# The first pair of heads in layers 0 and 2 of a four-layer kernel: put in place by one-hot products instead of through memory

**Profile.** How to read it: one execution, slowest core, us unless ns; L and a number is a source line. 1 busy time by engine, 2 the same in 40 slices (tenths; PEclk the granted TensorE clock), 3 DMA queues, 4 the chain that set the end, 5 groups by cost and what they waited for, 6 DMA issues and landing times. The chain is left out here.

```text
span 914.1 us, 13439 instructions; the slowest of 8 cores (902.4 to 914.1 us)
## 1 busy us (share of the span) xinstructions
PE 825.6 (90%) x4415; PEld 609.0 (67%) x4415; DVE 635.7 (70%) x1401; ACT 439.1 (48%) x949; POOL 442.0 (48%) x436
## 2 busy tenths in 40 slices
PE   4889999997989999999999999999896779978975
PEld 3655555665757877787787787778674666655554
DVE  4667879655678696786959778695676265658656
ACT  3435445544355563655547465564554133426434
POOL 1245556665767465575556656553404241315331
PEclk9899999998999999999999999999897979989998
DMA  6723443402542314223222422322100764452010
GB/s 164 193 96 110 123 117 94 127 24 57 149 127 62 115 50 124 82 71 95 89 83 80 127 81 68 95 93 70 47 1 9 228 237 147 145 173 71 1 36 12
DMA packets 45991, 88.44 MB, mean 97 GB/s; under 512 B 7009, under 2 KB 7777, under 8 KB 45826
## 3 DMA queue, kind: packets, MB, share of 16 engines
q1 hardware_dynamic: 40578, 74.56, 26.9%
q10 hardware_dynamic: 5344, 13.01, 5.2%
HBM read 77.66 MB, written 12.91 MB: 99 GB/s over the span
## 5 line engine op out<-in xcount | busy, mean ns | idle before, releaser
L2121 POOL TENSOR_TENSOR mix_pieces_low<-ring,mix_pieces_high 128x512 fp32r<-128x512 f32 x109 | 142.4, 1328 | 88.9 <-ACT mix_pieces_high L2117 88.9
L2117 ACT ACTIVATE mix_pieces_high<-ring 128x512 fp32r<-128x512 f32 x109 | 64.4, 619 | 49.3 <-PE banks L112 20.4
L110 PE MATMUL banks<-xnT_high,mix_pieces_high 128*128 128x512 f32 x192 | 83.0, 432 | 0.8 <-DVE ret_rope_b L2718 0.8
L2697 DVE SCALAR_TENSOR_TENSOR ret_dec<-ret_rows,mix_lw,ret_limit 128x128 f32<-128x128 f32 x128 | 79.3, 678 | 0.1
L111 PE MATMUL banks<-xnT_low,mix_pieces_high 128*128 128x512 f32 x192 | 75.9, 395 | 0.0
L112 PE MATMUL banks<-xnT_high,mix_pieces_low 128*128 128x512 f32 x192 | 75.8, 395 | 0.0
L2619 POOL TENSOR_TENSOR mix_qT<-ret_rope_a,ret_rope_b 128x512 f32<-128x512 f32 x32 | 44.6, 1392 | 57.8 <-DVE ret_rope_b L2718 50.4
L1756 DVE TENSOR_REDUCE l_mcol<-banks 128x2 fp32r<-128x1024 f32 (+1 forms) x64 | 49.8, 813 | 30.0 <-PE banks L1463 29.8
L869 ACT ACTIVATE l_probs<-banks 128x1024 f32<-128x1024 f32 (+1 forms) x48 | 41.9, 878 | 59.3 <-PE banks L733 59.3
L628 POOL TENSOR_TENSOR mixed<-mixed,l_acted 128x512 f32<-128x512 f32 x28 | 36.8, 1316 | 64.9 <-ACT l_acted L853 64.9
L973 DVE CUSTOM_DVE_ANT_0 banks<-banks,l_later 128x512 f32<-128x512 f32 (+3 forms) x128 | 59.1, 517 | 4.6 <-PE banks L717 4.2
(11 more groups left out here) (370 smaller groups left out, 2246.6 us busy)
## 6 DMA issues: line engine op xcount, KB each, us to landing
l_qp<-l_q SPq DMA_DIRECT2D x32, 256.0 KB, 4.5
ring<-in_l_wo SPq DMA_DIRECT2D x32, 256.0 KB, 2.9
ret_rows<-decay_rows SPq DMA_DIRECT2D x32, 256.0 KB, 3.6
ring<-in_l_gw SPq DMA_DIRECT2D x32, 256.0 KB, 3.0
ring<-in_l_q SPq DMA_DIRECT2D x29, 256.0 KB, 2.8
mix_we_raw<-in_l_we ACTq DMA_DIRECT2D x14, 512.0 KB, 5.3
l_q<-l_qh SPq DMA_DIRECT2D x16, 256.0 KB
l_kp<-l_k SPq DMA_DIRECT2D x16, 256.0 KB, 3.7
```

The lines of the kernel that those rows point to most:

```text
L110: pe.matmul(out, lh, rh, start=(start and c == 0), stop=False)
L2117: act.activation(self.wh[:, slot, :], self.raw(i), ACT.Copy).then_inc(self.w_high, 1)
L2121: pool.tensor_tensor(self.wl[:, slot, :], self.raw(i), f32(self.wh[:, slot, :]), ALU.subtract).then_inc(self.w_low, 1)
L2697: last = dve.scalar_tensor_tensor(out=dec[:, s % 2, h, :], in0=rows[:, s % ROWS, h, :], scalar=lw[:, t, c:c + 1], in1=limit[:, :], op0=ALU ...
```

**Starting point.**

- three runs, median: 926.46 us (916.98 to 933.43)
- profiled execution: 915.8 us, slowest core's span 914.1 us
- granted TensorE clock, by core: 0.957 to 0.966
- TensorE (PE) busy: 825.6 us, 90% of the span
- VectorE (DVE) busy: 635.7 us, 70%
- ScalarE (ACT) busy: 439.1 us, 48%
- GpSimd (POOL) busy: 442.0 us, 48%

**Reference program.**

```python
# layer 0
q = (x @ wq).reshape(B, T, N_HEADS, HEAD_DIM); k = x @ wk; v = x @ wv
scores = jnp.einsum('bqhd,bkd->bhqk', q, k) * scale      # causal mask, softmax
out = jnp.einsum('bhqk,bkd->bqhd', probs, v).reshape(B, T, C) @ wo
y_all = jax.nn.relu(jnp.einsum('bsd,edh->bseh', x, W_e) + b_e)   # mean of the two chosen
# layer 2
q = (x @ Wq.T + bq).reshape(b, l, h, hd); k = (x @ Wk.T + bk)...; v = (x @ Wv.T + bv)...
scores = jnp.einsum('bhqd,bhkd->bhqk', q, k) / math.sqrt(hd)     # causal mask, softmax
y = jnp.einsum('bsd,od->bso', x, weight) + bias                   # plus the adapter's part
```

**Patch.** In both layers pair 0 is no longer loaded. VectorE writes one-hot matrices (`place`, in a buffer that is free until late in the layer), one for the slots of the high part and one for those of the low part. TensorE multiplies them with the high and low parts of the projection, which puts the rows of the first two heads on their partitions in a bank; ScalarE copies the queries from there (in layer 2 VectorE also copies the keys and adds the -1 of the pad row). `rows(0, r)` stand among the early tiles or value products, and the maxima of pair 0 among their evictions. Pairs 1 to 3 are loaded as before, and counts of arrivals for slot 0 are one less. In layer 2 the maxima's load of pair 0 is issued earlier in ScalarE's order.

```diff
+def place_columns(core, dve, out, slots, E):
+    return dve.tensor_copy(out.rearrange("p (h s r) -> p h s r", h=2, r=E)[:, :, slots, :],
+                           core.ident[:, 0:2 * E].rearrange("p (h r) -> p h r", h=2).unsqueeze(2).broadcast_to(
+                               [P, 2, len(range(*slots.indices(4))), E]))
...
# layer 0
+        place = oh[:, KC - 1, 0:2 * P].rearrange("p (i n) -> p i n", i=2)
+        PAIR_BANK = 2
...
+        def arrivals(m):
+            return 16 * (m // QS + (m % QS > 0))
...
-            for m in range(PG):
+            for m in range(1, PG):
                 load_pair(m)
...
-                if r == 0:
-                    pe.wait_ge(q_in[m % QS], 16 * (m // QS + 1))
+                if m == r == 0:
+                    pe.wait_ge(pair_kept, 1)
+                elif r == 0:
+                    pe.wait_ge(q_in[m % QS], arrivals(m))
...
-            for i in range(AHEAD):
-                if bank_of(i) == FREE_BANK:
-                    pe.wait_ge(q_low, 1)
-                tile(i, 0, KC)
+            def place_queries():
+                pe.wait_ge(prepared, 4)
+                pe.wait_ge(q_high, 1)
+                pe.matmul(ps[:, PAIR_BANK, :], place[:, 0, :], qh[:, :], start=True, stop=False)
+                pe.wait_ge(q_low, 1)
+                pe.matmul(ps[:, PAIR_BANK, :], place[:, 1, :], ql[:, :], start=False, stop=True).then_inc(pair_turned, 1)
+
+            tile(0, 0, KC)
+            place_queries()
+            tile(1, 0, KC)
             pe.wait_ge(k_ready, 1)
+            rows(0, 0)
+            tile(2, 0, KC)
+            pe.wait_ge(biased_done, 2)
+            rows(0, 1)
+            tile(3, 0, KC)
+            pe.wait_ge(biased_done, 3)
+            pe.wait_ge(v_kept, 1)
+            rows(0, 2)
...
             split_high(1)
+            act.wait_ge(pair_turned, 1)
+            act.activation(qp[:, 0, :], ps[:, PAIR_BANK, :], ACT.Copy).then_inc(pair_kept, 1)
             chunk(4)
...
             add_bias(1)
+            maxima(0, 0)
             low_chunk(dve, chunk_low_v, 6)
+            maxima(0, 1)
             add_bias(2)
             add_bias(3)
+            maxima(0, 2)
+            keep_maxima(0)
...
# layer 2
+            def place_pair():
+                pe.wait_ge(places_made, 4)
+                pe.wait_ge(q_low, 1)
+                pe.matmul(ps[:, PAIR_Q_BANK, :], place[:, 0, :], qh[:, :], start=True, stop=False)
+                pe.matmul(ps[:, PAIR_Q_BANK, :], place[:, 1, :], ql[:, :], start=False, stop=True).then_inc(pair_turned, 1)
+                pe.wait_ge(k_low, 1)
+                pe.matmul(ps[:, PAIR_K_BANK, :], place[:, 2, :], kh[:, :], start=True, stop=False)
+                pe.matmul(ps[:, PAIR_K_BANK, :], place[:, 3, :], kl[:, :], start=False, stop=True).then_inc(pair_turned, 1)
...
-            for t in range(3):
-                value_product(t)
-            pe.wait_ge(q_low, 1)
+            value_product(0)
+            place_pair()
+            value_product(1)
+            pe.wait_ge(mask_made, 1)
+            rows(0, 0)
+            value_product(2)
+            pe.wait_ge(v_kept, 2)
+            rows(0, 1)
             value_product(3)
-            pe.wait_ge(k_low, 1)
+            pe.wait_ge(v_kept, 3)
+            rows(0, 2)
             adapter_product()
...
             low_chunk(dve, 0)
+            dve.memset(f32(place[:, :, :]), 0.0).then_inc(places_cleared, 1)
+            dve.wait_ge(places_cleared, 1)
+            for i, slots in enumerate((slice(0, 3, 2), slice(1, 2), slice(0, 2), slice(2, 3))):
+                place_columns(core, dve, place[:, i, :], slots, E).then_inc(places_made, 1)
             low_chunk(dve, 2)
...
-            for t in range(NT):
-                keep_values(t)
+            keep_values(0)
+            dve.wait_ge(pair_turned, 2)
+            dve.wait_ge(minus_in, 16)
+            dve.tensor_scalar(kp[:, 0, :], ps[:, PAIR_K_BANK, :], minus[:, 0:1], None, ALU.add).then_inc(pair_kept, 1)
+            keep_values(1)
+            maxima(0, 0)
+            keep_values(2)
+            maxima(0, 1)
+            keep_values(3)
+            maxima(0, 2)
+            keep_maxima(0)
             keep_adapter()
```

More of the change, by code:

```diff
@@ L485, in mix_and_experts @@
         k_ready, v_kept = st.sem("k_ready"), st.sem("v_kept")
-        rows_scored, max_taken, max_kept, cleared = (st.sem("rows_scored"), st.sem("max_taken"), st.sem("max_kept"),
-                                                     st.sem("cleared"))
+        rows_scored, max_taken, max_kept, prepared = (st.sem("rows_scored"), st.sem("max_taken"), st.sem("max_kept"),
+                                                     st.sem("prepared"))
         cols_scored, exp_done, selected = st.sem("cols_scored"), st.sem("exp_done"), st.sem("selected")
@@ L497, in mix_and_experts @@
                                                   st.sem("x_done"))
+        place = oh[:, KC - 1, 0:2 * P].rearrange("p (i n) -> p i n", i=2)
+        pair_turned, pair_kept = st.sem("pair_turned"), st.sem("pair_kept")
+        PAIR_BANK = 2
         norm_of = TileNorm(core, st, range(NT))
@@ L772, in _ @@
                         cols(n, r)
[L773 to L777, removed]
+                    if -LEAD < n < NP - LEAD:
                         rows(n + LEAD, r)
@@ L1026, in gate @@
                 gate_x(core, dve, t, th[:, t // 2, t % 2, :], ps[:, OUT_BANKS[t], :], chain, x_done, scale=0.5)
-            dve.memset(f32(mcol[:, :, :]), 0.0).then_inc(cleared, 1)
-            dve.wait_ge(cleared, 1)
+            dve.memset(f32(mcol[:, :, :]), 0.0).then_inc(prepared, 1)
+            dve.wait_ge(prepared, 1)
             dve.memset(vaug[:, :, E:2 * E], 1.0)
+            dve.memset(f32(place[:, :, :]), 0.0).then_inc(prepared, 1)
+            dve.wait_ge(prepared, 2)
+            place_columns(core, dve, place[:, 0, :], slice(0, 3, 2), E).then_inc(prepared, 1)
+            place_columns(core, dve, place[:, 1, :], slice(1, 2), E).then_inc(prepared, 1)
             dve.wait_ge(consts_in, 32)
@@ L1056, in _ @@
                         turn_values(turn_at(n))
-                    if n + LEAD < NP:
+                    if -LEAD < n < NP - LEAD:
                         maxima(n + LEAD, r)
@@ L1243, in mix_and_branch @@
         xo_turned, xo_high, xo_low, x_kept = st.sem("xo_turned"), st.sem("xo_high"), st.sem("xo_low"), st.sem("x_kept")
+        place = oh[:, KC - 1, :].rearrange("p (i n) -> p i n", n=P)
+        places_cleared, places_made, pair_turned, pair_kept = (st.sem("places_cleared"), st.sem("places_made"),
+                                                               st.sem("pair_turned"), st.sem("pair_kept"))
+        minus, minus_in = st.sb("minus", [P, 1]), st.sem("minus_in")
+        PAIR_Q_BANK, PAIR_K_BANK = 4, 2
         XO_BANK = OUT_BANKS[0]
@@ L1327, in _ @@
             sp.dma_start(vb[:, :], ins["l2_bv"].partition_broadcast(P)).then_inc(bias_in, 16)
+            sp.dma_start(minus[:, :], ins["minus"]).then_inc(minus_in, 16)
             sp.dma_start(mask, ins["mask_parts"]).then_inc(consts_in, 16)
@@ L1446, in rows @@
                 n = m - LEAD
-                if r == 0:
-                    pe.wait_ge(q_in[m % QS], 16 * (m // QS + 1))
-                    pe.wait_ge(k_in[m % QS], 16 * (m // QS + 1))
+                if m == r == 0:
+                    pe.wait_ge(pair_kept, 2)
+                elif r == 0:
+                    pe.wait_ge(q_in[m % QS], arrivals(m))
+                    pe.wait_ge(k_in[m % QS], arrivals(m))
                 if m >= 1 and (n < 0 or n == r == 0):
@@ L1541, in choose_own @@
                     last.then_inc(x_chosen, 1)
+            def place_pair():
[6 more added lines that the diff above has]
+                pe.matmul(ps[:, PAIR_K_BANK, :], place[:, 3, :], kl[:, :], start=False, stop=True).then_inc(pair_turned, 1)
             turned_product(0, 0)
             turned_product(0, 1)
-            for t in range(3):
-                value_product(t)
-            pe.wait_ge(q_low, 1)
+            value_product(0)
[6 more added lines that the diff above has]
+            rows(0, 1)
             value_product(3)
-            pe.wait_ge(k_low, 1)
+            pe.wait_ge(v_kept, 3)
+            rows(0, 2)
             adapter_product()
-            pe.wait_ge(v_kept, 1)
             last_use = ("v", 3)
-            pe.wait_ge(mask_made, 1)
             for n in range(-LEAD, NP):
@@ L1557, in _ @@
                         cols(n, r)
-                    if n + LEAD < NP:
-                        if n == -LEAD and r:
-                            pe.wait_ge(v_kept, r + 1)
+                    if -LEAD < n < NP - LEAD:
                         rows(n + LEAD, r)
@@ L1639, in load_maxima @@
                 act.wait_ge(max_kept, m + 1)
-                act.wait_ge(q_in[m % QS], 16 * (m // QS + 1))
+                if m == 0:
+                    act.wait_ge(pair_kept, 2)
+                else:
+                    act.wait_ge(q_in[m % QS], arrivals(m))
```

(6 more changed lines are left out.)

**After the run.** Faster: a run takes 1.2% less time than it did.

The changed kernel took 909.83 us (median of ten runs) against 919.29 us for the kernel before on the same chips; the ratio is 0.9884, 95% interval 0.9849 to 0.9919. That is 10.7 us less (919.29 x 0.0116), inside 2%, and clear of the measurement's noise. The ratio leaves out the runs in which a group of cores was slowed by a lower clock, so it isn't the quotient of the two medians, which lie 9.5 us apart.

What follows compares the result with a forecast made beforehand. TensorE was taken to bound the stretches where the change acts, busy 90% of the span. Gains of 4.6 us (layer 0) and 6 us (layer 2) sum to 10.6, so 926.5 becomes about 916 us, 8 in 10 between 906 and 925.

Steps and rivals of the forecast that it cites:

- 4.6 in layer 0: Start of layer 0's attention: losses of 5.6 us go, less 0.5 for placing products and 0.5 for a new wait.
- 6 in layer 2: Start of layer 2's attention: column scores start near 740 instead of 746.24, a gain of about 6 us.
- The slow pace behind the wait: Layer 0, tile after the wait: twelve products start 0.43 us apart against 0.24, losing about 2.4 us.
- the forecast's two losses: Layer 0: TensorE's 3.25 us wait for the first pair and about 2.4 us of slow pace; 5.6 us together.
- the 0.5 us allowed: Layer 0: 0.5 us off for a new wait, as VectorE takes maxima between the biases that free banks.
- the path that the forecast laid out: Layer 2: adapter end 727.5, placing, row scores, query and key products to about 737, VectorE's work, column scores near 740.
- 3.1: Layer 2, after the adapter product: four placing products 0.9 us plus the pair's row scores 2.2 us.
- The next pair: The pair after the placed one, now loaded first, should be there in time; no size given.
- The feared loss: VectorE holds up ScalarE and the next weights, TensorE pauses elsewhere and slows, the products are pure cost: 929 us.

**Why the prediction was right, and which term was mis-sized.**

The forecast was 10.6 us less, 4.6 in layer 0 and 6 in layer 2, for a time of 916 us. The ratio 0.9884 of 919.29 us is 10.7 us less; the median after was 909.83 us. The 6 us between forecast and median come from the time before: it was 926.46 us in its first three runs and 919.29 us in ten, 7.2 us lower. That the sum came out within 0.1 us is in part luck, since layer 0 brought less than forecast and layer 2 more.

- **Main cause.** TensorE no longer stands until the first pair has gone out to memory and come back, and no longer runs at half clock behind that. With the rows scored where they stood before, and the one-hot placing kept, the start of layer 0's attention (keys' transposes to first column scores) took 24.1 us and that of layer 2's (last product of layer 1's retention to first column scores) 59.2 us. When TensorE was in addition made to wait for loads of the same size, issued as before, they took 29.6 and 66.55 us, against 29.15 and 64.45 us before the change. The wait alone takes the whole gain away. It shows in the whole program too: the median span of the eight cores was 909.8 us before the change, 901.8 us with the placing and late rows, and 910.6 us with that wait added.
- **The slow pace behind the wait is a cost of its own.** The forecast counted 2.4 us in layer 0 for twelve products that start 0.43 instead of about 0.23 us apart. Before, the granted clock of that tile was 0.50 (1.2 GHz), after 3.25 us in which TensorE did nothing. With twelve unread products put into the wait it was 1.00 (2.4 GHz), and the stretch took 27.0 instead of 29.15 us, although the load came no earlier. The Trainium skill, "TensorE: Matmul & The Clock Gate", section "What's actually happening", says that a gate sets the clock between two levels by how busy the engine has recently been. The traces of these two tiles agree with that. From the pair's first row scores to the first column scores it took 13.55 us before and 11.7 with the products, so 1.85 us by the median, less than the 2.4 forecast. The rows that the forecast used are of core 6, where this part was 14.4 us long, more than on most. In layer 2 unread products left most cores standing, and the stretch didn't shorten (65.9 us). On the two cores where they filled the wait, and on one core of the kernel before, the clock stayed at 1.00 and the same part took 11.9 to 12.1 us, against a median of 14.45 before: about 2.4 us, an estimate from three cores.
- **Layer 0 was the mis-sized term: 3.85 us came instead of 4.6.** With the rows scored behind the tiles as before, 5.05 us came out, with the two placing products in it; the forecast's two losses less these products make 5.15. Within that the pace was smaller than forecast and the wait larger: row scores started 12.3 us after the transposes instead of 15.2, placing products included. What cost more than the 0.5 us allowed was putting row scores between tiles, 25.3 us against 24.1. TensorE's waits for biases did go up as forecast, from 0.6 us before to 1.2 or more, against 0.4 to 0.8 with the rows scored late. The forecast put nothing for the breaks. There are two more groups of row scores between the tiles; on either side of a group two starts lie about 0.33 us apart and not 0.23 (39.76 and 40.09 us, against 40.33 and 40.56 further on). Those breaks, and row scores that run longer in small groups, are the rest of the 1.2 us as far as single timelines show it.
- **Layer 2 went by the path that the forecast laid out: 6.6 us against about 6.** It said that the column scores would end up waiting for the low part of the second keys and for pair 1's maxima on VectorE. After the change they wait 1.84 us, for just those reductions (1.88 us for three). Before, 4.96 us for the keys and 2.89 us for the maxima's load stood there. The second of these was no loss of its own: the column scores started 1.67 us after the same reductions began, against 1.42 us after the change, so VectorE's path held them nearly as long. What shortened is the time from the start of the adapter's last product to the column scores, from 19.1 to 9.6 us on core 6. Ahead of it the placing products and the pair's row scores cost 1.95 us there where the forecast had 3.1; a wait of 1.15 us for GpSimd, which stood ahead of the value products before, was gone on that core.
- **The next pair was in time in layer 0, and only just in layer 2.** With the loads of pair 0 put back ahead of the others and nobody waiting for them, layer 0's stretch took 25.55 and layer 2's 59.3 us, 0.25 and 1.45 us more than in the change. So at most these 1.7 us of the gain are traffic and order of loads, a part that the forecast had not priced apart. In the changed kernel two of eight cores stood for 1.25 us ahead of the second pair's row scores in layer 2, and their stretch took 59.3 and 58.9 us against 57.6 to 57.9 on the others.
- **Neither attention gave it back.** From first to last column scores layer 0 took 126.8 us before and 126.6 after, layer 2 106.05 and 106.6. With only layer 0 changed its stretch was 25.3 us, with only layer 2 changed that one's was 58.15: in these stretches the two gains add. The whole times of these two were too uncertain to show it (interval 1.1 to 1.3% to either side).
- **The feared loss is real, but rare.** The forecast's way to a slower kernel was VectorE holding up ScalarE and the weights, TensorE pausing and its pace falling there. In the profiled execution of the change no core shows a long wait of this kind. With layer 0 alone changed, core 3 does: expert weights landed late, VectorE stood for 4.27 us ahead of a bias, TensorE for 2.36 us behind it, and products then started 0.43 us apart. Its stretch took 29.1 us, as much as before the change. With pair 0's loads put back one core did the same (1.95 us, stretch 28.5 us). With the rows scored late none did. In layer 2 the one-hot matrices took 0.48 us of clearing and 0.90 us of copies on VectorE, which afterwards still stood for 2.01 us until the mask landed.

**What to carry to other kernels.**

Where a stage starts by sending its first operand out to memory only to rearrange partitions, a product with a one-hot matrix (0.23 us per 128x512 here) can put the first piece in place while loads serve the later ones; it is worth the wait that ends last on TensorE, plus the pace lost behind it, and both can be read from the rows before. Price the pace apart: twelve unread products in the gap told it from the wait, and so did single cores that kept the full clock. Score the placed piece where the next dependence asks for it: interleaving it with the early products lost 1.2 us in layer 0, and won 1.35 us in layer 2, where the columns otherwise waited for the maxima's load. Interleaving also ties TensorE to whatever stands in the other engine's order: one late load of weights cost one core the whole gain of its layer. Look at all eight cores, not at the median alone, as the slowest sets the time.

**What the runs showed of the hardware.**

- Layer 0's way through memory is long: before, the last store was issued at 27.92 us, the loads from 36.73, and the first scores started at 40.51, which is 12.6 us for rows of 256 KB. SyncE's timeline before:

```profile
27.92 0.56 SPq L571 DMA_DIRECT2D l_q<-l_ql  x1
...
36.73 2.84 SPq L581 DMA_DIRECT2D l_qp<-l_q  x4
```

  The loads, which wait for the stores, were issued 8.8 us after the last of these. The Trainium skill, "DMA: Bandwidth & Descriptors", section "Anatomy of one DMA — SWDGE (gpsimd) path", says of transfers issued from GpSimd that the semaphore comes only once the last byte is confirmed in the target memory. These were issued from SyncE, and no run here divides the 8.8 us between such a receipt and the moving of the data.
- TensorE stood for 1.30 us in layer 0 and kept the full clock behind it, where 3.25 us had cost it. In layer 2 a stand of 2.33 us still lowered it (0.52 from 731.0 to 734.3 us), though eighteen products had run right before. The length of the stand alone did not decide it: before the change one core stood for 2.77 us at this place and kept 1.00, while with the products another stood for 2.23 us and got 0.51.
- The same source order gave different waits on different cores: the start of layer 2's attention, with the rows scored late, ran from 58.4 to 62.2 us over eight cores of one run. Interleaved it ran from 57.6 to 59.3 us.
- Heavy traffic did not slow TensorE: behind the unread products a tile of twelve products ran at full clock in 2.96 us with the DMA engines' share at 1.01.
